# LayerNorm's normalisation moved from VectorE to ScalarE, its per-token bias formed by GpSimd

**Profiler page.** One profiled execution on the slowest core, in us unless ns is written; L12 is line 12 of the kernel. 1 busy time (PEld: TensorE's weight loads), 2 busy tenths in 40 slices (PEclk: granted clock), 3 DMA queues, 4 the chain that ended last, 5 costly groups with the idle time before them and its releaser, 6 DMA issues.

```text
span 950.6 us, 11688 instructions
## 1 busy us (share of the span) xinstructions
PE 810.0 (85%) x3691; PEld 477.2 (50%) x3691; DVE 632.5 (67%) x1376; ACT 549.7 (58%) x950; POOL 369.5 (39%) x324
## 2 busy tenths in 40 slices
PE   3898988834998988988887969999999999997887
PEld 2665765523665766655554334343434443335565
DVE  5758567799758577566678957746775784426653
ACT  3675776511675766855645434565544546864665
POOL 4676787511576776755570000000000000014555
PEclk9899999975899999999997569998999999999989
DMA  8000010000000000000005050005005003000000
GB/s 216 27 0 0 1 83 29 1 0 0 1 1 0 0 1 1 1 1 0 1 1 132 0 135 1 1 2 134 1 2 133 1 1 113 1 1 1 11 11 23
DMA packets 18425, 25.36 MB, mean 27 GB/s; under 512 B 5660, under 2 KB 14280, under 8 KB 18120
## 3 DMA queue, kind: packets, MB, share of 16 engines
q1 hardware_dynamic: 17208, 24.60, 9.9%
q10 hardware_dynamic: 1136, 0.14, 0.1%
q0 software_dynamic: 32, 0.00, 0.0%
HBM read 8.35 MB, written 3.67 MB: 13 GB/s over the span
## 4 chain that ended last, share of the span: by engine, by line
PE 43%; DVE 26%; issue 11%; POOL 9%; ACT 6%; SPq 3%; DMA 1%; DVEq 0%; POOLq 0%; ACTq 0%
PE ps L992 8%; PE ps L1004 7%; PE ps L1013 6%; PE ps L976 6%; POOL qst L621 5%; DVE hb L1560 4%; DVE work L1735 4%; POOL kst L621 4%; DVE xn L1425 3%; PE ps L687 2%; PE ps L689 2%; PE ps L688 2%; PE ps L779 2%; PE ps L776 2%; PE ps L777 1%
## 5 line engine op out<-in xcount | busy, mean ns | idle before, releaser
L621 POOL TENSOR_TENSOR qst<-hb,qst 128x512 fp32r<-128x512 f32 x144 | 188.8, 1316 | 120.8 <-ACT qst L1158 119.2
L1158 ACT ACTIVATE qst<-hb 128x512 fp32r<-128x512 f32 x240 | 150.9, 629 | 121.8 <-DVE hb L1560 121.5
L1315 ACT ACTIVATE hb<-ps 128x512 f32<-128x512 f32 x256 | 139.1, 602 | 109.5 <-PE ps L992 106.8
L1560 DVE TENSOR_TENSOR hb<-hb,ps 128x512 f32<-128x512 f32 x192 | 129.3, 683 | 75.7 <-ACT hb L1149 43.3
L621 POOL TENSOR_TENSOR kst<-hb,qst 128x512 fp32r<-128x512 f32 x96 | 127.3, 1332 | 88.7 <-ACT qst L1158 88.1
L1741 DVE TENSOR_REDUCE mc<-ps 128x1 f32<-128x512 f32 x192 | 122.4, 685 | 52.1 <-PE ps L976 51.1
L612 POOL TENSOR_TENSOR rstd<-ve,neghalf 128x4 f32<-128x4 f32 x24 | 24.5, 1021 | 321.9 <-DVE ve L1420 320.9
L1149 ACT ACTIVATE hb<-ps,b1T 128x512 f32<-128x512 f32 x160 | 109.6, 685 | 15.5 <-PE ps L689 15.2
L992 PE MATMUL ps<-qst,kst 98*128 98x512 f32 x256 | 107.5, 445 | 8.2 <-DMA qst<-mt 3.6
L777 PE MATMUL ps<-qst,kst 128*128 128x512 f32 x240 | 96.5, 402 | 0.0
L992 PEld LDWEIGHTS ps<-qst,kst 98*128 98x128 f32 x256 | 48.4, 195 | 81.1 <-ACT hb L1315 62.2
(11 more groups left out here) (252 smaller groups left out, 1396.3 us busy)
## 6 DMA issues: line engine op xcount, KB each, us to landing
qst<-qk SPq DMA_DIRECT2D x48, 128.0 KB, 2.4
kst<-qk SPq DMA_DIRECT2D x48, 128.0 KB, 2.4
ffn_split<-qst SPq DMA_DIRECT2D x1, 1920.0 KB, 6.0
qst<-ffn_split SPq DMA_DIRECT2D x1, 1920.0 KB, 7.5
x<-in_L_attn_x_dram SPq DMA_DIRECT2D x2, 512.0 KB, 6.0
hb<-in_L_ffn_w_dram SPq DMA_DIRECT2D x1, 1024.0 KB, 8.7
out_dram<-x SPq DMA_DIRECT2D x4, 256.0 KB, 2.3
ffn_split<-kst SPq DMA_DIRECT2D x1, 640.0 KB, 9.0
```

Source lines behind the costliest of these rows:

```text
L621: nc.gpsimd.tensor_tensor(hidden_lo[u % SLOTS], hslot(S, u, True), hidden_hi[u % SLOTS].bitcast(F32), ALU.subtract).then_inc(hid_lo, 1)
L1158: A(hidden_hi[u % SLOTS], hslot(S, u, True), ACT.Copy).then_inc(hid_hi, 1)
L1315: A(probs[:, n % 2, j, :], ps[:, at % SC_BANKS, :], ACT.Exp, scale=HD ** -0.5).then_inc(A1.ex, 1)
L1560: V.tensor_tensor(hslot(S, u, True), hslot(S, u, False), ps[:, G_BANKS[f.gate(u) % 2], :], ALU.mult).then_inc(S.gated, 1)
```

**Starting point.**

- median of 3 runs: 947.82 us
- the profiled execution's own time: 952.46 us
- its span: 950.6 us
- granted TensorE clock, mean: 0.922

**Computes.**

```python
x = x + 0.5 * _L0_ffn_ref(_layernorm(x, axis=-1), ...)   # 8 experts of 256, top 2, and 2 shared; GELU
x = x + _L0_attn_ref(_layernorm(x, axis=-1), ...)        # time mix with two scans along the tokens
x = x + 0.5 * _L0_ffn_ref(_layernorm(x, axis=-1), ...)
x = x + 0.5 * _L1_ffn_ref(_layernorm(x, axis=-1), ...)   # 16 experts of 64, top 4 in 2 groups, and 1 shared; SiLU
x = x + _L1_attn_ref(_layernorm(x, axis=-1), ...)        # 8 heads of 32 over 1024 tokens
x = x + 0.5 * _L1_ffn_ref(_layernorm(x, axis=-1), ...)
```

**Patch.** The 96 VectorE operations that write `xn` become ScalarE activations `Identity(x * rstd + shift)` with scale and bias per token. POOL adds epsilon, forms rstd as before, and computes shift = -mean * rstd: three operations more for each chunk, each ordered behind the one before through a semaphore. VectorE no longer adds epsilon. In the unit loops ScalarE does the step at the place where VectorE had it; in the time mix, at the start and in attention it has places of its own in ScalarE's order. Two semaphores are merged into others (`b2_zero` into `cchain`, `ld_b2` into `ld_f1`).

```diff
-                self.round = 19 if ffn.gelu else 20
+                self.round = 18 if ffn.gelu else 19
...
+        shift = sb("shift", [P, 2, TT])
+        epsilon = sb("epsilon", [P, TT])
+        negone = sb("negone", [P, TT])
...
+            nc.gpsimd.memset(epsilon[:], EPS)
+            nc.gpsimd.memset(negone[:], -1.0)
...
+            inorder = [Chain(pool, pchain)]
+
             def pow_ln(S, n, slot=0):
                 pool.wait_ge(S.st, n + 1)
-                nc.gpsimd.tensor_tensor(rstd[:, slot, :], ve[:, slot, :], neghalf[:], ALU.pow).then_inc(S.rs, 1)
+                inorder[0](nc.gpsimd.tensor_tensor(ve[:, slot, :], mv[:, slot, :, 1], epsilon[:], ALU.add))
+                inorder[0](nc.gpsimd.tensor_tensor(rstd[:, slot, :], ve[:, slot, :], neghalf[:], ALU.pow))
+                inorder[0](nc.gpsimd.tensor_tensor(shift[:, slot, :], mv[:, slot, :, 0], rstd[:, slot, :], ALU.mult))
+                nc.gpsimd.tensor_tensor(shift[:, slot, :], shift[:, slot, :], negone[:], ALU.mult).then_inc(S.rs, 1)
...
             def ffn(S, then=None, beside=None):
+                first = inorder[0].base + inorder[0].n
                 with pool.Fori(0, NCH - 2) as i:
+                    inorder[0] = Chain(pool, pchain, POOL_ROUND * i + first)
                     main(S, i, (S, i + 1), (S, i + 2))
+                assert inorder[0].n == POOL_ROUND, inorder[0].n
+                inorder[0] = Chain(pool, pchain, POOL_ROUND * (NCH - 2) + first)
...
-            STEPS_ACT = {"xh": split_hi, "lg": logits, "sg": scores, "ce": gates}
+            def normalise(S, n, slot=0):
+                act.wait_ge(S.rs, n + 1)
+                for t in range(TT):
+                    last = A(xn[:, slot, t, :], xtile(n, t), ACT.Identity, bias=shift[:, slot, t:t + 1],
+                             scale=rstd[:, slot, t:t + 1])
+                last.then_inc(S.xn, 1)
+
+            STEPS_ACT = {"norm": normalise, "xh": split_hi, "lg": logits, "sg": scores, "ce": gates}
...
             def start(S):
+                for n in range(2):
+                    normalise(S, n, n)
...
-            ffn(F0A, beside=lambda u: run_named(MIX_BESIDE.get(u, ()), {"xt": mix_before}, A0), before_last=split_f1)
+            ffn(F0A, beside=lambda u: run_named(MIX_BESIDE.get(u, ()), 
+                {"norm": lambda S, n: normalise(S, n, n % 2), "xt": mix_before}, A0), before_last=split_f1)
             mix_exp(0)
             mix_exp(1)
+            normalise(A0, 3, 1)
             mix_gate(0)
             mix_gate(1)
             mix_before(A0, 3)
             mix_exp(2)
+            normalise(F0B, 0, 0)
             mix_exp(3)
             split_hi(F0B, 0)
             mix_gate(2)
+            normalise(F0B, 1, 1)
             mix_gate(3)
...
+                if b and m == 0:
+                    for h in range(2):
+                        normalise(A1, 2 + h, h)
...
-                ch(last)
-                V.tensor_scalar(ve[:, slot, :], mv[:, slot, :, 1], EPS, None, ALU.add).then_inc(S.st, 1)
-
-            def normalise(S, n, ch, slot=0):
-                dve.wait_ge(S.rs, n + 1)
-                for t in range(TT):
-                    last = V.tensor_scalar(xn[:, slot, t, :], xtile(n, t), mv[:, slot, t, 0:1], rstd[:, slot, t:t + 1],
-                                           ALU.subtract, ALU.mult)
-                last.then_inc(S.xn, 1)
+                last.then_inc(S.st, 1)
...
-            run_named(("norm3",), STEPS_MIX, A0)
             mix_sums(0)
...
-            run_named(("norm0",), STEPS_MIX, F0B)
             mix_invert(1)
...
-            run_named(("norm1",), STEPS_MIX, F0B)
             mix_divide(2)
...
-                    dve.wait_ge(A1.tt, h + 1)
-                    normalise(A1, 2 + h, a1, h)
```

More of the change, by code:

```diff
@@ L57 @@
 LOWEST = -3.4e38
+POOL_ROUND = 3
 class Ffn:
@@ L315, in macaron_kernel @@
         hid_lo = sem("hid_lo")
-        ld_x0, ld_x1, ld_r, ld_w1, ld_a, ld_w2, ld_f1, ld_b, ld_b2, ld_c = (
-            sem(n) for n in ("ld_x0", "ld_x1", "ld_r", "ld_w1", "ld_a", "ld_w2", "ld_f1", "ld_b", "ld_b2", "ld_c"))
+        ld_x0, ld_x1, ld_r, ld_w1, ld_a, ld_w2, ld_f1, ld_b, ld_c = (
+            sem(n) for n in ("ld_x0", "ld_x1", "ld_r", "ld_w1", "ld_a", "ld_w2", "ld_f1", "ld_b", "ld_c"))
         cchain, consts, consts1 = sem("cchain"), sem("consts"), sem("consts1")
         set_t = sem("set_t")
-        b2_zero = sem("b2_zero")
+        pchain = sem("pchain")
         set_act = sem("set_act")
@@ L464, in _ @@
             sp.dma_start(raw1[:, 1024:W1], shared_up).then_inc(ld_f1, 16)
-            sp.wait_ge(b2_zero, 1)
+            sp.wait_ge(cchain, 4)
             for part in range(3):
@@ L468, in _ @@
                     at = 32 * part + 8 * r
-                    sp.dma_start(b2raw[at:at + 8, :], b2).then_inc(ld_b2, 16)
+                    sp.dma_start(b2raw[at:at + 8, :], b2).then_inc(ld_f1, 16)
             sp.wait_ge(set_t, 1)
-            sp.wait_ge(ld_f1, 32)
+            sp.wait_ge(ld_f1, 16 * 11)
             dn1 = raw1_dn.rearrange("p (u d) -> p u d", d=P)
@@ L517, in _ @@
             nc.gpsimd.memset(neghalf[:], -0.5)
-            nc.gpsimd.memset(b2raw[:, :], 0.0).then_inc(b2_zero, 1)
-            nc.gpsimd.memset(b2s[:, :], 0.0).then_inc(b2_zero, 1)
-            pool.wait_ge(cchain, 2)
+            nc.gpsimd.memset(epsilon[:], EPS)
+            nc.gpsimd.memset(negone[:], -1.0)
+            nc.gpsimd.memset(b2raw[:, :], 0.0).then_inc(cchain, 1)
+            nc.gpsimd.memset(b2s[:, :], 0.0).then_inc(cchain, 1)
+            pool.wait_ge(cchain, 4)
             nc.gpsimd.affine_select(out=ident[:], in_=ident[:], compare_op=ALU.not_equal, fill=1.0, base=0,
@@ L530, in _ @@
             nc.gpsimd.memset(tri4[:], 1.0).then_inc(cchain, 1)
-            pool.wait_ge(cchain, 6)
+            pool.wait_ge(cchain, 8)
             nc.gpsimd.affine_select(out=identb[:], in_=identb[:], compare_op=ALU.not_equal, fill=1.0, base=0,
@@ L538, in _ @@
             nc.gpsimd.memset(csplit[:], 0.0).then_inc(consts, 1)
-            cc = 6
+            cc = 8
             def pick_rows(E):
@@ L575, in second_biases @@
             def second_biases():
-                pool.wait_ge(b2_zero, 2)
                 pool.wait_ge(ld_c, 16 * 6)
@@ L580, in second_biases @@
                 nc.gpsimd.tensor_tensor(sb2h[:, :], sb2c[:, 0:1], sb2c[:, 1:2], ALU.add).then_inc(set_p, 1)
-                pool.wait_ge(ld_b2, 16 * 9)
+                pool.wait_ge(ld_f1, 16 * 11)
                 nc.gpsimd.tensor_copy(b2s[0:96, :], b2raw[:, :]).then_inc(set_p, 1)
@@ L1227, in split_f1 @@
                 if u == 12:
-                    act.wait_ge(ld_f1, 64)
+                    act.wait_ge(ld_f1, 16 * 13)
                     A(f1_hi, raw1, ACT.Copy).then_inc(set_act, 1)
@@ L1351, in _ @@
             ffn(F0B, then=F1A)
-            ffn(F1A, beside=lambda u: run_named(READ_BESIDE.get(u, ()), {"read": lambda S, h: project_step(0, h)}, A1))
+            ffn(F1A, beside=lambda u: run_named(READ_BESIDE.get(u, ()), {
+                "norm": lambda S, h: normalise(S, h, h), "read": lambda S, h: project_step(0, h)}, A1))
             for m in range(READ_HALVES, STEPS):
@@ L1548, in _ @@
             STEPS_DVE = {"stats": lambda S, n, slot=0: stats_of(S, n, S.chain, slot),
-                         "norm": lambda S, n, slot=0: normalise(S, n, S.chain, slot),
                          "xl": lambda S, n: split_lo(S, n, S.chain), "rank": rank, "order": order, "pair": pair,
@@ L1570, in start @@
                 S.chain = Chain(dve, S.dch)
-                for step in ("stats", "norm"):
-                    for n in range(2):
-                        STEPS_DVE[step](S, n, n)
+                for n in range(2):
+                    STEPS_DVE["stats"](S, n, n)
                 set_up_router()
@@ L1661, in _ @@
             STEPS_MIX = {"stats": lambda S, n: stats_of(S, n, S.chain, n % 2),
-                         "norm": lambda S, n: normalise(S, n, S.chain, n % 2), "mix": mix}
+                         "mix": mix}
             start(F0A)
@@ L1709, in normalised @@
                     stats_of(A1, 2 + h, a1, h)
-                for h in range(2):
-                    dve.wait_ge(A1.tt, h + 1)
-                    normalise(A1, 2 + h, a1, h)
             def project_step(b, m):
@@ L1800, in add_out @@
                     V.tensor_tensor(xv, ps[:, 6 + h, :].rearrange("p (t d) -> p t d", t=TT), xv, ALU.add).then_inc(A1.xu, 1)
-            READ_STEPS = {"stats": lambda S, h: stats_of(S, h, a1, h), "norm": lambda S, h: normalise(S, h, a1, h),
+            READ_STEPS = {"stats": lambda S, h: stats_of(S, h, a1, h),
                           "read": lambda S, h: project_step(0, h)}
```

**After the run.** The edit cost 1.4% of the run time.

The changed kernel takes 963.53 us (median of 4 runs, 959.69 to 964.6) against 948.81 us (median of 4 runs). The ratio is 1.0137, 95% interval 1.0088 to 1.0186: slower by 13 us, where 936 us was forecast. Stage differences read from these two traces add up to 7 us. So the ratios of the timed runs carry the sizes, and a stage, which is read from one trace of each kernel, shows where time goes.

What follows compares the result with a forecast made beforehand. VectorE was taken to bound the time mix, TensorE nearly the feed-forward chunks, apart from waits on other engines. Terms -5.5 -5.5 -4 +1 +2 = -12 us gave 936 us, 80% between 924 and 949.

Steps and rivals of the forecast that it cites:

- a gain in the time mix: Time-mix stage, VectorE the limit: four chunks' normalisations move to ScalarE, nearly all on the path; 5 to 6 us gained.
- gains in the unit loops of both kinds of feed-forward: Feed-forward chunks: 5.5 us gained over eight chunks of the first kind, 4 us over eight of the second.
- small costs at the start and in attention: Start: ScalarE normalises after its weight copy, about 1 us; attention: TensorE waits for eight tiles once, about 2 us.
- about 0.8 us added to the wait: First-kind feed-forward chunks: POOL's three added short operations lengthen the wait for rstd by about 0.8 us.
- the forecast of 0.7 us gained for a chunk: First-kind feed-forward: xn about 1.3 us earlier, less POOL's wait; 0.7 us net for each of eight chunks, 5.5 us.
- the 4 us forecast for this kind of feed-forward: Second-kind feed-forward: statistics are early, ScalarE hardly waits; 0.5 us gained for each of eight chunks, 4 us.
- 0.28 us or less: Time-mix stage: ScalarE's assumed time for one 128x128 tile, so a chunk in about 1 us.
- The rival that the prediction named: First-kind chunks: ScalarE's wait for POOL stops TensorE, 8 x 2.5 us lost, about 961 us; slower by over 1%: 0.06.

Runs made afterwards that it cites:

- POOL's part alone: Against the kernel before: POOL makes epsilon and shift in four ordered operations, all 96 normalisations stay on VectorE, shift unused; 971.25 us, ratio 1.0223.

**Why the prediction was wrong.**

The forecast was 936 us, 12 us faster, from a gain in the time mix, gains in the unit loops of both kinds of feed-forward, and small costs at the start and in attention. The kernel became 13 us slower, a ratio of 1.0137 (1.0088 to 1.0186).

**The main cause is POOL's three added operations** (epsilon, mean times rstd, the sign) on the way from the statistics to the normalisation. With these operations alone, and every normalisation left on VectorE, the kernel took 971.25 us, 2.2% above the kernel before. With all normalisations on ScalarE and POOL doing the power alone it took 951.83 us, even with the kernel before (ratio 1.0025, 0.9998 to 1.0052); that kernel uses the mean as the bias and leaves out the product and the sign, so its values are wrong and only its time counts. With two POOL operations, and right values, it took 956.40 us (ratio 1.0052, 1.0027 to 1.0077) and with all four 963.53 (1.0137). The time follows the number of operations in POOL's chain; the step from one to two is within the noise, the step to four is not.

These operations are 11 of the 13 us lost, and not the whole distance to the forecast: without them the kernel is even with the one before and not 12 us faster. The rest is mainly in two terms that are told below: the unit loops of the first feed-forward kind gained nothing, and attention cost more.

**The step that failed: "about 0.8 us added to the wait", counted only as a smaller gain.** The length was right: POOL's four operations take 1.85 us from start to end, the power alone took 1.01. What was missed is that the old schedule had no slack at this point. In a chunk of the second such feed-forward, F0B, the power ended at 266.30 us and VectorE needed it at 266.33. What is added to that chain there is a wait of an engine that works in order, and the hidden units behind it wait too, for this engine and for the low parts that POOL makes later: with POOL's part alone TensorE stood 0.87 and 1.35 us in such a chunk, where it had stood 0.72. With POOL's part alone VectorE waited 21.5 us in 16 places instead of 2.8 us in 4; in the full change ScalarE waited 27.2 us in 13, of which 11.5 us in two places of the time mix where it had time to spare, and with POOL's power alone 11.4 us in 4, two in the time mix and two in F1A's last chunk, none in a unit loop. In the unit loops of F0B the forecast of 0.7 us gained for a chunk became a stage that is 1.9 us longer (153.33 against 151.45 us); with the short POOL chain it was even (151.59).

**The gain itself was not there either.** Without POOL's added operations the two stages of this kind, F0A and F0B, should have shown the forecast 5.5 us and more. F0A behind its first chunk took 112.68 us against 113.39 and F0B 151.59 against 151.45, 0.6 us in all. The tiles of a chunk were ready 22.05 us after the chunk before, 1.0 us earlier than VectorE's (23.06), and TensorE waited 0.2 us for them over F0B instead of 4.1. Yet the stage was no shorter. ScalarE spends 1.64 us on a chunk's tiles in which it makes no hidden units, and over F0B VectorE's gates waited 21.9 us for ScalarE's activations, against 10.6 us before. That this took the gain back is a reading of the traces; no run separates it.

**A second way in which POOL's operations cost time, which the prediction had not seen.** In the chunks of F1A and F1B other than F1A's last nothing waits for the shift, and still they were not faster. POOL's subtraction of a hidden part moved later by 0.8 us and fell on small VectorE operations. Timelines of POOL and then VectorE, in the kernel before and in the kernel after:

```profile
431.82 1.27 POOL L621 TENSOR_TENSOR qst<-hb,qst 128x512 fp32r<-128x512 f32 x1
433.50 1.30 POOL L621 TENSOR_TENSOR qst<-hb,qst 128x512 fp32r<-128x512 f32 x1 [0.41 <-ACT qst L1158]
...
432.68 0.49 DVE L1449 TENSOR_TENSOR cmp<-cmp,tri 128x64 bf16<-128x64 bf16 x1
433.20 0.20 DVE L1450 TENSOR_TENSOR cmp<-cmp 128x64 bf16<-128x64 bf16 x1
```

```profile
432.24 2.54 POOL L633 TENSOR_TENSOR qst<-hb,qst 128x512 fp32r<-128x512 f32 x2
...
432.29 1.33 DVE L1474 TENSOR_TENSOR cmp<-cmp,tri 128x64 bf16<-128x64 bf16 x1
433.65 1.18 DVE L1475 TENSOR_TENSOR cmp<-cmp 128x64 bf16<-128x64 bf16 x1
```

Before, VectorE's two 128x64 operations (part of the ranking that chooses the experts) took 0.49 and 0.20 us; the first ended at 433.17 us, just behind POOL's operation (433.09), and the second ran while POOL was idle. After, two POOL operations ran without a gap from 432.24 to 434.78, and the same two took 1.33 and 1.18 us, ending at 433.62 and 434.83. The second ends where POOL's pair does. VectorE's next gate came later by it, TensorE waited 1.73 us for the hidden part, and F1A's first three chunks took 73.95 us; with the short POOL chain they took 71.10 us, against 73.82 before, and the two operations took 0.48 and 0.19 us again. So the 4 us forecast for this kind of feed-forward were real, 2.7 us in F1A's first three chunks and 1.9 us in F1B in that run's profile, and POOL took them back. The granted clock does not explain it: F1A's first two chunks took 25.63 and 25.69 us in the full change and 24.31 and 24.16 with the short chain, at 1.00 in both. The Trainium skill, page "SBUF — State Buffer", section "SBUF: two separate sides", says that VectorE and GpSimd contend for one pair of ports as a lock held for a whole instruction: whichever starts first keeps it and the other waits; on VectorE's side this holds for an operation in a two-port mode, or for one with two inputs from SBUF beside a GpSimd one that reads SBUF. The trace agrees with it as far as the two stretched operations go: each has two inputs from SBUF, the second ends 0.05 us behind POOL's pair (434.83 and 434.78), and the first at 433.62, 0.11 us behind the middle of the pair (an estimate, half of its 2.54 us).

**A tile on ScalarE was sized from the wrong row.** "0.28 us or less" came from a plain copy out of PSUM. The activation with scale and bias per token takes 480 ns, and four of them 1.65 us, not "about 1 us", against VectorE's 1.11 us in the time mix and 3.14 us in F0B. The Trainium skill, page "ScalarE: Activation LUTs", section "What ACT_TABLE_LOAD costs", gives 186 ns plus 0.833 ns an element plus about 93 ns for each pointer operand; an estimate from it is 186 + 107 + 186 = 479 ns, and the trace agrees with it. The waits still rule: with POOL's chain short and the same 481 ns tiles the kernel was even with before.

**The time mix was right in size, in part by luck.** Its open part, between the two feed-forwards, went from 62.16 to 56.72 us, 5.4 us, where 5 to 6 were forecast. The forecast counted four normalisations there; there are three. Their 1.11, 1.11 and 2.06 us and one wait of 1.12 add up to 5.4 us, so the size came out although one normalisation too many was counted. Here VectorE was the limit and ScalarE had room: it waited 5.78 and 5.67 us for two of the three shifts without harm.

**Attention was too small a term.** Forecast at 2 us, it cost more: with attention's four chunks back on VectorE and all else as changed, the kernel took 954.01 us, ratio 1.0049 (1.0008 to 1.0090) against 1.0137. About 8 us hang on them. The trace shows 2.2 us in F1A's last chunk, where ScalarE waited 3.22 and 2.22 us for POOL, and 3.9 us in attention, where TensorE stood 3.34 us for tiles that VectorE used to have ready about 110 us ahead. Behind this stop the granted clock was 0.61 over 3 us, where it was 1.00 before. With POOL's power alone the stop was the same, 3.35 us, the clock was 0.50 over 6 us (the level of 1.2 GHz), a 128x512 matmul took 0.63 us instead of 0.40, and attention took 373.07 us, 7.0 us more than before; with two POOL operations it took 371.56. This overlaps with the main cause, since part of F1A's share is a wait for the shift. Undoing the one alone gives back 11 us of 13, undoing the other alone 8, so the two can't be added, and no run undid both.

**The start was mis-sized.** Forecast at 1 us, it cost 3 us in the trace: the first high part began at 16.91 us instead of 13.39, since ScalarE did all eight tiles (3.17 us) behind its weight copy. Undoing it gave 3.2 us in the profile, but no difference in the ratios (1.0048 against 1.0049), so its share of the measured time is not settled.

The rival that the prediction named, ScalarE standing in order behind POOL, was the right kind of mechanism in the wrong size: it was given 2.5 us in each of eight chunks and 961 us in all, while in F0B's chunks the net cost was half a microsecond each and F0A behind its first chunk was unchanged (113.32 against 113.39 us). That its 961 us lie near the measured 963.53 is luck.

What stays open: moving the change's gains alone (time mix and F1 on ScalarE with a short chain, attention and start on VectorE) was not tried. Nor does a run say why POOL's operations cost more with the normalisations on VectorE (ratio 1.0223) than with them on ScalarE (1.0137).

**What to carry to other kernels.**

Before an operation is moved between engines, price what its new form asks of the engine that feeds it: here the scale-and-bias form needed three small operations on POOL, and these decided the time, while the 96 moved ones together changed nothing that can be told (ratio 1.0025). Compare, in the trace, when the producer ends with when the consumer is ready; where the gap is nothing (266.30 and 266.33 us here), what is added to the producer becomes a wait for everything in order behind it. Move a step only at the places where the giving engine is the limit, and leave it where an engine had the result ready long ahead.

**What the runs showed of the hardware.**

- An Identity activation of 128x128 f32 from SBUF with scale and bias per partition takes 480 ns (477 to 514 over 96), four in a row 1.65 us. It is hardly stretched by what POOL does, while VectorE's operation for the same tile ranged from 333 to 1397 ns.
- When TensorE had stood for 3.34 us in attention, its granted clock, 1.00 until then, was 0.61 over the 3 us from 624 us on; with a stop of 3.35 us in another run it was 0.50 from 616 to 622 us, and a 128x512 matmul took 0.63 us instead of 0.40.
- Four ordered POOL operations on 128x4 take 0.20, 1.01, 0.20 and 0.20 us with some 0.08 us between them, 1.85 us in all.
- Moving a POOL operation by 0.8 us stretched two VectorE operations of 0.49 and 0.20 us to 1.33 and 1.18 us; with POOL's operation back at its old place they took 0.48 and 0.19.
